# Storing and loading large chunks in two parts of 16 rows, and a new order of the first transfers

### Which function is being tuned?

```python
def ref(embeddings, W0, W1, W2):          # embeddings (B, 32, 16)
    x0 = embeddings
    xk = x0
    outs = []
    for W in (W0, W1, W2):                # (32, 32, 64), (32, 64, 64), (32, 64, 64)
        xk = relu(einsum('bmd,bhd,mhk->bkd', x0, xk, W))
        outs.append(sum(xk, axis=2))
    return concatenate(outs, axis=1)      # (B, 192)

e = stack([tbl_f[ids[:, f]] for f in range(32)], axis=1)
h = concatenate([ref(e, W0, W1, W2), dense_ctx], axis=1)   # (B, 208)
h = maximum(h @ W_top1 + b_top1, 0)       # (B, 512)
h = maximum(h @ W_top2 + b_top2, 0)       # (B, 256)
y = h @ W_top3                            # (B, 1)
```

### What was edited?

The indices' transfer is waited for by ScalarE before it issues the weights. In SyncE's list, `w2` moves from second place to behind the loads of chunk 1, and ScalarE stores chunk 1 after its first layer-0 state. Each chunk of 32 rows is handled as two parts of 16 rows: a scratch tensor, two stores, an `x_rep` load, two `m_rep` loads (tiles 0 to 4 and 5 to 7) and semaphores of its own for each part. `m_rep` is laid out part by part. VectorE makes the layer-0 products of such a chunk in three operations where it were two: five tiles of part 0, then two and three tiles of part 1.

```diff
--- before.py
+++ after.py
@@ -22,7 +22,11 @@
 BO = [sum(CB[:c]) for c in range(NC)]
 COLS = [b * D for b in CB]
 HALF = [n // 2 for n in COLS]
-QUARTER = [n // Q for n in COLS]
+QUARTER = COLS[0] // Q
+
+PARTS = [b // 16 for b in CB]
+PART = COLS[0]
+PG = 16 // Q
 GATHERS = [b // Q for b in CB]
 GATHER0 = [sum(GATHERS[:c]) for c in range(NC)]
 MAXC = max(COLS)
@@ -51,9 +55,10 @@
 POOL_FROM = 5
 L0_AT = {3: (0, 2), 5: (0, 3), 6: (0, 4)}
 
-LOADS = [("store", 0, 0), ("w2", 0, 0), ("m", 0, 0), ("m", 0, 1), ("store", 1, 0), ("m", 0, 2), ("m", 0, 3), ("m", 1, 0), ("m", 1, 1)]
+LOADS = [("store", 0, 0, 0), ("m", 0, 0, 0), ("m", 0, 0, 1), ("m", 0, 0, 2), ("m", 0, 0, 3), ("m", 1, 0, 0), ("m", 1, 0, 1), ("w2", 0, 0, 0)]
 for _c in range(BY_SQUARES, NC):
-    LOADS += [("store", _c, 0), ("x", _c, 0), ("m", _c, 0), ("m", _c, 1), ("m", _c, 2)]
+    LOADS += [("store", _c, 0, 0), ("x", _c, 0, 0), ("m", _c, 0, 0), ("store", _c, 1, 0), ("m", _c, 0, 1), ("x", _c, 1, 0), ("m", _c, 1, 0), ("m", _c, 1, 1)]
+
 
 
 
@@ -61,7 +66,10 @@
 
     if c == 0:
         return [(t, t + 2) for t in range(0, T, 2)]
-    return ((0, 4), (4, T)) if c < BY_SQUARES else ((0, 2), (2, PRODUCTS), (PRODUCTS, T))
+    return ((0, 4), (4, T)) if c < BY_SQUARES else ((0, PRODUCTS), (PRODUCTS, T))
+
+
+L0_FIRST = 2
 
 
 def cols(i):
@@ -125,16 +133,16 @@
             return ctx.enter_context(nc.semaphore(name))
 
 
-        x0_dram = [nc.dram_tensor(f"x0_scratch{c}", [2 * M, COLS[c]], F32).ap() for c in range(NC)]
+        x0_dram = [[nc.dram_tensor(f"x0_scratch{c}_{h}", [2 * M, PART], F32).ap() for h in range(PARTS[c])] for c in range(NC)]
 
         ids_sb = sb("ids_sb", [128, GATHER0[-1] + GATHERS[-1] + 4], I32)
         rows_sb = sb("rows_sb", [128, GATHER0[-1] + GATHERS[-1]], U32)
         gath = [sb(f"gath{c}", [128, GATHERS[c], D]) for c in range(NC)]
 
-        x_blocks = [sb(f"x_blocks{c}", [128, Q, QUARTER[c]]) for c in range(BY_SQUARES)]
+        x_blocks = [sb(f"x_blocks{c}", [128, Q, QUARTER]) for c in range(BY_SQUARES)]
         xsq = [sb(f"xsq{c}", [128, COLS[c]]) for c in range(BY_SQUARES)]
         x_rep = [sb(f"x_rep{c}", [128, COLS[c]]) if c >= BY_SQUARES else None for c in range(NC)]
-        m_rep = [sb(f"m_rep{c}", [128, T, COLS[c]]) for c in range(NC)]
+        m_rep = [sb(f"m_rep{c}", [128, PARTS[c], T, PART]) for c in range(NC)]
         early1_sb = sb("early1_sb", [128, EARLY1])
         early2_sb = sb("early2_sb", [128, EARLY2])
         w0_sb = sb("w0_sb", [128, PRODUCTS, K])
@@ -192,10 +200,10 @@
         w0_ready = sem("w0_ready")
         diag_summed = sem("diag_summed")
         diag_ready = sem("diag_ready")
-        gathered = [sem(f"gathered{c}") for c in range(NC)]
-        x0_stored = [sem(f"x0_stored{n}") for n in range(2)]
-        xrep_in = [sem(f"xrep_in{c}") for c in range(NC)]
-        m_in = [[sem(f"m_in{c}_{j}") for j in range(len(m_pieces(c)))] for c in range(NC)]
+        gathered = [[sem(f"gathered{c}_{h}") for h in range(PARTS[c])] for c in range(NC)]
+        x0_stored = [[[sem(f"x0_stored{c}_{h}_{n}") for n in range(2)] for h in range(PARTS[c])] for c in range(NC)]
+        xrep_in = [[sem(f"xrep_in{c}_{h}") for h in range(PARTS[c])] for c in range(NC)]
+        m_in = [[[sem(f"m_in{c}_{h}_{j}") for j in range(len(m_pieces(c)))] for h in range(PARTS[c])] for c in range(NC)]
         blocks_cleared = sem("blocks_cleared")
         blocks_by_dve = sem("blocks_by_dve")
         blocks_by_act = sem("blocks_by_act")
@@ -234,10 +242,17 @@
 
             for j, (t0, _) in enumerate(m_pieces(c)):
                 if t0 < t1:
-                    eng.wait_ge(m_in[c][j], 16)
-
-        def gathered_all(eng, c):
-            eng.wait_ge(gathered[c], 16 * GATHERS[c])
+                    for h in range(PARTS[c]):
+                        eng.wait_ge(m_in[c][h][j], 16)
+
+        def m_at(c, t0, t1):
+
+            if PARTS[c] == 1:
+                return m_rep[c][:, 0, t0:t1, :].rearrange("p t (a c) -> p t a c", a=2)
+            return m_rep[c][:, :, t0:t1, :].rearrange("p a t c -> p t a c")
+
+        def gathered_all(eng, c, h=0):
+            eng.wait_ge(gathered[c][h], 16 * PG)
 
         def block_of(c, q, copy):
             at = slice(M * q, M * q + M)
@@ -257,45 +272,44 @@
 
             eng.wait_ge(rep_copied, i - POOL_FROM + 1)
 
+        def store(eng, c, h=0):
+
+            gathered_all(eng, c, h)
+            for again in range(2):
+                row = x0_dram[c][h][M * again:M * again + 1, :]
+                by_quarter, by_feature = [QUARTER, Q], [PART, M]
+                rows = [by_quarter, by_feature] if c < BY_SQUARES else [by_feature, by_quarter]
+                dst = bass.AP(row.tensor, row.offset, rows + [[1, QUARTER]])
+                eng.dma_start(dst, gath[c][:, PG * h:PG * h + PG, :].rearrange("r g d -> r (g d)")).then_inc(x0_stored[c][h][again], 16)
+
         block = ctx.enter_context(nc.Block())
 
         @block.sync
         def _(sp):
             sp.dma_start(ids_sb[:, :], ids).then_inc(ids_in, 16)
-            def store(c):
-
-                n, n4 = COLS[c], QUARTER[c]
-                gathered_all(sp, c)
+            def load_x_rep(c, h):
+
+                row = x0_dram[c][h][0:1, :]
+                src = bass.AP(row.tensor, row.offset, [[PART, M], [0, Q], [1, PART]])
+                sp.wait_ge(x0_stored[c][h][0], 16)
+                sp.dma_start(x_rep[c][:, PART * h:PART * h + PART], src).then_inc(xrep_in[c][h], 16)
+
+            def load_m(c, h, j):
+
+                t0, t1 = m_pieces(c)[j]
+                row = x0_dram[c][h][t0:t0 + 1, :]
+                src = bass.AP(row.tensor, row.offset, [[PART, M], [T * PART, Q], [1, (t1 - t0) * PART]])
                 for again in range(2):
-                    row = x0_dram[c][M * again:M * again + 1, :]
-                    by_quarter, by_feature = [n4, Q], [n, M]
-                    rows = [by_quarter, by_feature] if c < BY_SQUARES else [by_feature, by_quarter]
-                    dst = bass.AP(row.tensor, row.offset, rows + [[1, n4]])
-                    sp.dma_start(dst, gath[c][:, :, :].rearrange("r g d -> r (g d)")).then_inc(x0_stored[again], 16)
-
-            def load_x_rep(c):
-
-                row = x0_dram[c][0:1, :]
-                src = bass.AP(row.tensor, row.offset, [[COLS[c], M], [0, Q], [1, COLS[c]]])
-                sp.wait_ge(x0_stored[0], 16 * (c + 1))
-                sp.dma_start(x_rep[c][:, :], src).then_inc(xrep_in[c], 16)
-
-            def load_m(c, j):
-
-                n, (t0, t1) = COLS[c], m_pieces(c)[j]
-                row = x0_dram[c][t0:t0 + 1, :]
-                src = bass.AP(row.tensor, row.offset, [[n, M], [T * n, Q], [1, (t1 - t0) * n]])
-                for again in range(2):
-                    sp.wait_ge(x0_stored[again], 16 * (c + 1))
-                sp.dma_start(m_rep[c][:, t0:t1, :], src).then_inc(m_in[c][j], 16)
-
-            for step, c, j in LOADS:
+                    sp.wait_ge(x0_stored[c][h][again], 16)
+                sp.dma_start(m_rep[c][:, h, t0:t1, :], src).then_inc(m_in[c][h][j], 16)
+
+            for step, c, h, j in LOADS:
                 if step == "store":
-                    store(c)
+                    store(sp, c, h)
                 elif step == "x":
-                    load_x_rep(c)
+                    load_x_rep(c, h)
                 elif step == "m":
-                    load_m(c, j)
+                    load_m(c, h, j)
                 else:
                     sp.dma_start(w_sb[2][:, :, :, :], w2).then_inc(w_in[2], 16)
             sp.wait_ge(state_ready[2], 3)
@@ -321,7 +335,7 @@
                     pool.indirect_dma_start(
                         out=gath[c][:, g, :], out_offset=None, in_=tables,
                         in_offset=bass.IndirectOffsetOnAxis(ap=rows_sb[:, n:n + 1], axis=0),
-                    ).then_inc(gathered[c], 16)
+                    ).then_inc(gathered[c][g // PG], 16)
             for n, (i, k) in enumerate(POOL_UNITS):
                 c, count = SLOTS[i][1], unit_tiles(i)
                 t = T - POOL_TILES[i] + count * k
@@ -330,9 +344,10 @@
 
                     pool.wait_ge(pool_used, n - POOL_RING + 1)
                 m_loaded(pool, c, T)
-                tiles = m_rep[c][:, t:t + count, :]
-                dst = prod_pool[:, n % POOL_RING, 0:count * cols(i)].rearrange("p (t c) -> p t c", t=count)
-                nc.gpsimd.tensor_tensor(dst, tiles, rep_sb[i][:, None, :].to_broadcast(list(tiles.shape)),
+                tiles = m_at(c, t, t + count)
+                dst = prod_pool[:, n % POOL_RING, 0:count * cols(i)].rearrange("p (t a c) -> p t a c", t=count, a=2)
+                state_rep = rep_sb[i][:, :].rearrange("p (a c) -> p a c", a=2)
+                nc.gpsimd.tensor_tensor(dst, tiles, state_rep[:, None, :, :].to_broadcast(list(tiles.shape)),
                                         ALU.mult).then_inc(pool_ready, 1)
 
         @block.vector
@@ -382,13 +397,13 @@
                 if c > BY_SQUARES:
 
```

(23 more changed lines are left out.)

### What does the profiler show before the change?

One profiled execution on the slowest core, in us unless ns is written; L12 is line 12 of the kernel. 1 busy time (PEld: TensorE's weight loads), 2 busy tenths in 40 slices (PEclk: granted clock), 3 DMA queues, 4 the chain that ended last, 5 costly groups with the idle time before them and its releaser, 6 DMA issues. The chain is left out here.

```text
span 119.5 us, 2267 instructions; the slowest of 8 cores (110.8 to 119.5 us)
## 1 busy us (share of the span) xinstructions
PE 102.5 (86%) x924; PEld 71.0 (59%) x924; DVE 78.3 (66%) x94; ACT 15.2 (13%) x39; POOL 66.6 (56%) x50
## 2 busy tenths in 40 slices
PE   4983398987766697798998999979999999999993
PEld 4972267755555495585343645645665666666791
DVE  2040102815999425979999799999999995990211
ACT  0400143600000000100001301110111011010212
POOL 0067750755647265863710681998498796993000
PEclk9999756999999769999999999999999999999999
DMA  2893166288123499127991099366000000000000
GB/s 51 193 278 73 15 167 203 25 233 300 17 51 95 89 250 376 35 28 125 315 357 57 8 245 416 127 125 235 7 3 5 0 0 0 0 16 0 0 0 3
DMA packets 6800, 13.51 MB, mean 113 GB/s; under 512 B 2147, under 2 KB 3701, under 8 KB 6790
## 3 DMA queue, kind: packets, MB, share of 16 engines
q1 hardware_dynamic: 4886, 11.34, 29.5%
q10 hardware_dynamic: 880, 1.77, 5.6%
q0 software_dynamic: 1024, 0.26, 3.6%
HBM read 12.81 MB, written 0.52 MB: 112 GB/s over the span
## 5 line engine op out<-in xcount | busy, mean ns | idle before, releaser
L415 DVE TENSOR_TENSOR prod<-m_rep,rep 128x1024 f32<-128x1024 f32 (+1 forms) x54 | 57.9, 1134 | 7.6 <-PE rep L571 3.2
L581 PE MATMUL slot_acc<-prod,w_sb 128*64 128x256 f32 (+1 forms) x528 | 53.8, 338 | 4.9 <-issue 3.9
L321 POOL DMA_INDIRECT gath<-in_tables,rows_sb x32 | 31.8, 993 | 28.0 <-ACT state L460 14.1
L581 PEld LDWEIGHTS slot_acc<-prod,w_sb 128*64 128x64 f32 x528 | 33.2, 140 | 22.1 <-issue 7.9
L335 POOL TENSOR_TENSOR prod_pool<-m_rep,rep_sb 128x1024 f32<-128x1024 f32 x14 | 34.7, 2508 | 13.6 <-ACT rep_sb L479 11.4
L581 PE MATMUL slot_acc<-prod_pool,w_sb 128*64 128x256 f32 x112 | 14.5, 380 | 0.0
L378 DVE TENSOR_TENSOR layer_prod<-m_rep,x_rep 128x1024 f32<-128x1024 f32 (+1 forms) x6 | 10.9, 1839 | 5.4 <-DMA m_rep<-x_scratch 5.4
L571 PE MATMUL rep<-state,early_sb 64*128 64x256 f32 (+1 forms) x80 | 10.2, 376 | 1.8 <-ACT state L460 1.8
L460 ACT ACTIVATE state<-slot_acc 128x256 f32<-128x256 f32 (+1 forms) x10 | 3.4, 342 | 55.5 <-PE slot_acc L581 48.9
L581 PEld LDWEIGHTS slot_acc<-prod_pool,w_sb 128*64 128x64 f32 x112 | 7.9, 137 | 4.2 <-issue 0.3
L571 PEld LDWEIGHTS rep<-state,early_sb 64*128 64x128 f32 x80 | 6.6, 199 | 5.4 <-ACT state L460 3.0
(11 more groups left out here) (42 smaller groups left out, 37.5 us busy)
## 6 DMA issues: line engine op xcount, KB each, us to landing
m_rep<-x_scratch SPq DMA_DIRECT2D x6, 768.0 KB, 9.0
m_rep<-x_scratch SPq DMA_DIRECT2D x5, 512.0 KB, 6.6
m_rep<-x_scratch SPq DMA_DIRECT2D x4, 256.0 KB, 4.4
wt_sb<-in_wt SPq DMA_DIRECT2D x2, 512.0 KB
x_rep<-x_scratch SPq DMA_DIRECT2D x3, 256.0 KB, 4.8
early_sb<-in_early ACTq DMA_DIRECT2D x1, 544.0 KB, 5.8
w_sb<-in_w ACTq DMA_DIRECT2D x1, 512.0 KB
gath<-in_tables,rows_sb POOLq DMA_INDIRECT x32
```

The costliest lines, as they stand in the source:

```text
L321: pool.indirect_dma_start(out=gath[c][:, g, :], out_offset=None, in_=tables, in_offset=bass.IndirectOffsetOnAxis(ap=rows_sb[:, n:n + 1], a ...
L415: nc.vector.tensor_tensor(dst, src, state_rep, ALU.mult).then_inc(unit_ready, 1)
L581: last = nc.tensor.matmul(acc[i % 2][K * a:K * a + K, 0:h], w_sb[l][:, v, t0 + k, :], src[:, at:at + h], start=start and k == 0, stop=stop ...
```

### How long did it take before?

| | |
|---|---|
| time, median of 3 runs | 123.16 us (121.41 to 124.57) |
| the profiled execution's own time | 121.26 us |
| its span, slowest core (6) | 119.5 us; the cores 110.8 to 119.5 us |
| granted TensorE clock of the cores | 0.942 to 0.985 |
| TensorE, VectorE busy | 102.5 us (86%), 78.3 us (66%) |
| GpSimd, ScalarE busy | 66.6 us (56%), 15.2 us (13%) |
| DMA moved | 13.51 MB in 6800 packets, 113 GB/s mean |

### Faster or slower?

Slower: a run takes 2.9% more time than it did.

The changed kernel takes 125.02 us (median of 10 runs, 124.37 to 131.15) where the kernel before takes 122.66 us (10 runs, 121.06 to 125.69). The ratio is 1.029, with a 95% interval from 1.0244 to 1.0335. In a profiled execution the spans of the cores are 117.5 to 123.4 us, where they were 110.8 to 119.5 us.

The account below looks back on a forecast made before the run. Where the change acts, DMA and VectorE were taken to set the pace. Gains of 3.5 + 4.2 = 7.7 us, less about 0.7 us given back, left 7 us: 116.0 us predicted, range 112.5 to 119.8.

Parts of the forecast that it names:

- An extra multiply, two store issues on ScalarE and more and smaller stores: Costs added by the change, claimed to give back about 0.7 us together, leaving 7 us of the 7.7 us gain.
- What is gained by 48 us: After chunk 2's layer-0 products: the ending chain is TensorE and VectorE work, no transfers, so the whole gain should last.
- The indices, and the gathers with them: At the start: ids, no longer sharing the queues with the weights, lands 3 us earlier, and the gathers with it.
- The state that releases gathers 12 to 15: Early stage: this state, whose first gather ran at 27.82 us, should come about 3.5 us earlier.
- The early weights: At the start: early1 leaves 2 to 3 us later and the pair sums wait for it, counted as 1.5 us.
- The wait of 2.83 us for the last pieces of chunk 0: VectorE's wait at chunk 0 goes, with w2 behind chunks 0 and 1 and the second store off SyncE's queue.
- From the store of chunk 2 to its last products: At chunk 2: store to end of second wait shrinks from 12.7 to about 8.5 us, a gain of 4.2 us.
- The way to the other side that the prediction named: Layer 0 of chunk 0 about 4 us later, SyncE transfers eat chunk 2's gain: 124.5 us; slower by over 2%: 0.04.

### Why was the prediction wrong?

The main cause of the loss: the layer-0 products of chunk 4 are made in three VectorE operations instead of two, while GpSimd multiplies. Each operation that meets a product of GpSimd under way takes 2.1 to 2.2 us more, close to the 2.35 us of one such product. Before, one operation of these products met GpSimd; now two do. They grew from 5.05 to 7.27 us on all eight cores. On four of the cores, the slowest among them, TensorE, left waiting, then fell to a granted clock near the lower level (0.54 on the slowest), and took 2.64 us there for 12 matmuls that had taken 1.52 us. From the start of these products to the end of the kernel it is 2.3 us more on the cores that kept the clock and 3.5 us more on the slowest, 2.9 us in the mean.

The measured loss is 2.9%, about 3.5 us. In the profiled executions the mean span of the cores grew by 3.8 us, and 2.9 us of them lie behind that start. The other 0.9 us were lost earlier: the new order brought the first gathered rows no sooner, and in the mean of the cores the layer-0 products of chunk 4 started at 71.4 us, before at 70.4 us. With the new order alone, chunks whole, the kernel took 1.0104 (1.0025 to 1.0182) of the time before.

Two runs show the main cause. With GpSimd held back until the products of chunk 4 were done, and all else as in the change, the three operations took 2.96 us and the kernel 0.9985 (0.9936 to 1.0034) of the time before. With two operations for chunk 4, one for each part, they took 5.05 us again on every core, 46.6 us passed from there to the end (46.1 us before the change), and the ratio was 1.0151 (1.0016 to 1.0286).

The Trainium skill, SBUF — State Buffer, section "SBUF: two separate sides", says that of a VectorE operation with two SBUF inputs and a GpSimd operation that reads SBUF, the one that starts first holds a shared pair of ports for the whole instruction, as an exclusive lock, and the other is blocked meanwhile. The traces agree: the products that read one operand from PSUM keep their 1.2 us beside GpSimd, and those with both operands in SBUF take 2.1 to 2.2 us more each when they come right behind another one, whatever their length (512 columns 2.85 us for 0.68, 768 columns 3.10 us for 0.95). One that starts later within a product of GpSimd pays less: with the new order alone, 1536 columns for chunk 4 began after a wait for data of 0.6 us on two cores and took 3.23 and 3.27 us, not 3.87 us. And the first operation of the three, which starts 0.7 us ahead of GpSimd, keeps its 1.48 us.

Step by step, as the prediction took them:

- An extra multiply, two store issues on ScalarE and more and smaller stores were to give back 0.7 us together. This step failed most: the multiply alone cost 2.2 us at chunk 4, and 3.5 us with the clock on the slowest core. It was priced without asking what GpSimd does at that moment. The profile before had already shown it: 1536 columns took 3.87 us for chunk 4 and 1.76 us for chunk 2.
- What is gained by 48 us was to last to the end, since only work of TensorE and VectorE follows. The work itself changed: from the start of the layer-0 products of chunk 4 to the end it was 46.0 to 46.2 us before and 48.3 to 49.6 us after, on every core.
- The indices, and the gathers with them, were to come 3 us earlier. The start was right on the slowest core, 3.23 against 6.69 us, the effect was not: the store of chunk 0 came at 12.58 against 13.22 us. In the mean of the eight cores the first gather started 2.2 us earlier and the store came 0.5 us later, 12.3 against 11.8 us. The gathers now run beside the weights, of which ScalarE issues the first at 2.65 us, before at 0.74 us; that this is what keeps them is argued, not tested. The slowest core, from which the step was read, was the one whose indices came last.
- The state that releases gathers 12 to 15 was to come 3.5 us earlier, the first term of the forecast 7.7 us. The first of these gathers started 2.2 us earlier on the slowest core (25.63 against 27.82 us) and 0.9 us earlier in the mean of the cores.
- The early weights were to hold up the pair sums, and 1.5 us were counted for it. They did not. The first of them was in use at 6.86 us, 0.3 us later than before, and the pair sums waited for gathered rows instead.
- The wait of 2.83 us for the last pieces of chunk 0 was to go. It went, and a wait of 3.05 us for TensorE stands there; on five other cores the wait there is one of 2.7 to 5.2 us for `m_rep` of chunk 1. In the kernel before, only the slowest core had a wait of that size for chunk 0; on the others none was over 1.5 us.
- From the store of chunk 2 to its last products 12.7 us were to become 8.5 us, the other term, 4.2 us. It stayed 12.7 us on the slowest core (34.25 to 46.95 us). The store of the second part does not follow its gathers at once: in SyncE's queue it stands behind the loads of the first part, which wait for the first part's store, and in the mean of the cores it was issued at 33.4 us, where the store of the whole chunk had been issued at 31.2 us. Moving it to ScalarE's queue issued it at 32.2 us in the mean, but its loads took longer then, and the kernel stayed at 1.0302 (1.0214 to 1.0391).
- The way to the other side that the prediction named, early weights so late that layer 0 of chunk 0 begins 4 us later, did not happen: the pair sums began 0.6 us earlier. Its other half did, that added transfers in SyncE's queue eat the gain at chunk 2. But the loss at chunk 4 is in neither half, so that its 124.5 us lie near the measured time is luck.

The forecast of 116.0 us thus failed twice: the gain of 7 us was not there, and a loss of about 3.5 us was not seen. What stays open: how the 0.9 us lost ahead of chunk 4 divides between the new order and the parts, how much of it is scatter between executions, and why TensorE's clock fell on four of the eight cores and not on the others. A run of the changed kernel with two operations that needed both parts of chunk 4 at once stayed at 1.029 (1.0191 to 1.0393), though on six cores these took 5.05 us: partly for new waits on data of up to 1.5 us, partly for an early stage that was later in that run for no reason that was found.

### What carries over to other kernels?

Before an elementwise operation with two SBUF operands is split, see in the timeline whether GpSimd multiplies at that moment: each piece pays the wait anew (2.1 to 2.2 us here), and the profile books it as busy time of VectorE, not as idle. Compare the mean length of one shape in different stretches; a shape that takes twice as long in one of them is waiting, not working. And when a transfer is issued earlier, ask what it will run beside: gathers that started 2.2 us earlier in the mean of the cores landed no earlier. A wait that is read from the slowest core alone can be that core's own (2.83 us there, at most 1.5 us on the other seven); look at the other cores before a gain is counted from it.

### What did the runs show that was not expected?

- Holding GpSimd back helps both engines: its three products took 7.05 us instead of 8.76 us, and VectorE's three of chunk 4 took 2.96 us instead of 7.27 us, so the changed kernel got 3% faster by a wait that was added (from 1.029 to 0.9985 of the kernel before).
- The first of the three operations of chunk 4 escapes only by about 0.7 us: GpSimd starts at 74.58 us, VectorE at 73.85 us. When it started later, as on most cores of a run with three operations put into the kernel before, it was hit too (1280 columns 3.61 us for 1.48), and the time rose by 5.2% (4.1 to 6.4%).
- A wait of VectorE cost TensorE its clock on four of eight cores: on the slowest, after a stretch with 1.12 us of work in 3.2 us, the granted clock was 0.54 for 2.8 us.
